# A mixture of experts whose first expert goes by tiles, and a last block without GpSimd's drain

## The diff under test

The engines take expert 0 of each mixture in tiles of 128 rows, with its own PSUM bank for each transpose; VectorE instead of ScalarE scales experts 0 to 2; GpSimd waits for each tile's answer instead of each expert's; and the last block is closed without GpSimd's drain. Counts of the semaphores are adapted by helpers (mark, by_vector, by_scalar, tiles), which give the count at which a tile or an expert is done. The core of the diff:

```diff
-    def run(self):
-
-        with self.nc.Block() as block:
+    def run(self, drain=True):
+
+        with self.nc.Block(no_gpsimd_drain=not drain) as block:
             for name in self.ENGINES:
...
-        plan2.run()
+
+        plan2.run(drain=False)
...
     ROWS, HIDDEN, REPLY = 0, 2, 4
+    TILE_BANKS = (0, 1, 6, 7)
     BUFFERS = 4
+    EARLY = 3
...
+    def mark(self, n, j=HT - 1):
+
+        if n < 0:
+            return 0
+        layer, e = divmod(n, EXPERTS)
+        return layer * (HT + EXPERTS - 1) + (j + 1 if e == 0 else HT + e)
+
+    def by_vector(self, n, j=HT - 1):
+
+        layer, e = divmod(n, EXPERTS)
+        return layer * (HT + self.EARLY - 1) + (j + 1 if e == 0 else HT + e)
+
+    def by_scalar(self, n):
+
+        if n < 0:
+            return 0
+        layer, e = divmod(n, EXPERTS)
+        return layer * (EXPERTS - self.EARLY) + max(0, e - self.EARLY + 1)
+
+    def tiles(self, n, j=HT - 1):
+
+        return n * HT + j + 1 if n >= 0 else 0
+
+    def former(self, n):
+
+        return n - 1 if n % EXPERTS == 1 else n - 2
...
+        def turn_tile(j):
+            pe.wait_ge(self.scaled, self.by_vector(begin, j) + CREDIT)
+            need(pe, self.rows_t, self.mark(begin - 1))
+            at = self.TILE_BANKS[j] * HALF
+            pe.transpose(ps[:, at:at + P], m["scaled"][:, 0, j * D:(j + 1) * D], ident).then_inc(self.rows_psum, 1)
+
+        def first_tile(j):
+            pe.wait_ge(self.rows_t, self.mark(begin, j) + CREDIT)
+            need(pe, self.hidden, self.mark(begin, j - 2) if j > 1 else self.mark(begin - 1))
+            at = (self.HIDDEN + j % 2) * HALF
+            pe.matmul(ps[:, at:at + P], m["w1"][:, 0, :], m["rows_t"][:, 0, j * P:(j + 1) * P], start=True,
+                      stop=True).then_inc(self.hidden_psum, 1)
+
+        def second_tile(j):
+            pe.wait_ge(self.hidden, self.mark(begin, j) + CREDIT)
+            need(pe, self.reply, self.tiles(begin, j - 2) if j > 1 else self.tiles(begin - 1))
+            at = (self.REPLY + j % 2) * HALF
+            pe.matmul(ps[:, at:at + D], m["hidden"][:, 0, j * P:(j + 1) * P], m["w2"][:, 0, :], start=True,
+                      stop=True).then_inc(self.reply_psum, 1)
+
...
-        transpose(0)
-        for e in range(EXPERTS):
+
+        for j in range(HT + 2):
+            if j < HT:
+                turn_tile(j)
+            if 1 <= j <= HT:
+                first_tile(j - 1)
+            if 2 <= j <= HT:
+                second_tile(j - 2)
+        transpose(1)
+        second_tile(HT - 1)
+        first(1)
+        second(1)
+        transpose(2)
+        for e in range(2, EXPERTS):
             first(e)
...
+        def copy_tile(j):
+            act.wait_ge(self.rows_psum, self.mark(begin, j) + CREDIT)
+            need(act, self.hidden_psum, self.mark(begin - 2))
+            at = self.TILE_BANKS[j] * HALF
+            act.copy(m["rows_t"][:, 0, j * P:(j + 1) * P], ps[:, at:at + P]).then_inc(self.rows_t, 1)
+
+        def hide_tile(j):
+            act.wait_ge(self.hidden_psum, self.mark(begin, j) + CREDIT)
+            need(act, self.reply_psum, self.mark(begin - 2))
+            at = (self.HIDDEN + j % 2) * HALF
+            act.activation(m["hidden"][:, 0, j * P:(j + 1) * P], ps[:, at:at + P], ACT.Relu, bias=m["b1"][:, 0:1]).then_inc(self.hidden, 1)
+
...
-        scale(0)
-        turn(0)
-        scale(1)
-        for e in range(EXPERTS):
+        copy_tile(0)
+        for j in range(HT):
+            if j + 1 < HT:
+                copy_tile(j + 1)
+            hide_tile(j)
+        turn(1)
+        hide(1)
+        turn(2)
+        scale(3)
+        for e in range(2, EXPERTS):
...
+        rows_of = lambda e: m["rows"][:, (begin + e) % self.BUFFERS, :, :]
+
+        def scale(e):
+            n, rows = begin + e, rows_of(e)
             dve.wait_ge(*self.arrived(n))
-
+            need(dve, self.rows_psum, self.mark(n - 2))
+            for j in range(HT):
+                last = dve.tensor_scalar(m["scaled"][:, e % 2, j * D:(j + 1) * D], rows[:, j, 0:D], rows[:, j, FACTOR:FACTOR + 1],
+                                         rows[:, j, SHIFT:SHIFT + 1], ALU.mult, ALU.add)
+                if e == 0 or j == HT - 1:
+                    last.then_inc(self.scaled, 1)
+
+        def keep(e):
+            dve.wait_ge(*self.arrived(begin + e))
+
+            rows = rows_of(e)
             dve.tensor_scalar(m["empty"][:, :], rows[:, :, NUMBER], 0.0, 2.0 * TOKENS, ALU.is_equal, ALU.mult)
             for j in range(HT):
                 dve.scalar_tensor_tensor(out=m["kept"][:, e % 2, j * D:(j + 1) * D], in0=m["b2"][:, e * D:(e + 1) * D],
                                          scalar=rows[:, j, GATE:GATE + 1], in1=rows[:, j, 0:D], op0=ALU.mult, op1=ALU.add)
             dve.drain()
             dve.scalar_tensor_tensor(out=m["home"][:, e, :], in0=m["empty"][:, :], scalar=-1.0, in1=rows[:, :, NUMBER], op0=ALU.add, op1=ALU.add)
-            need(dve, self.reply_psum, n + 1)
+
+        def answer(e):
+            n, rows = begin + e, rows_of(e)
+            if e > 0:
+                need(dve, self.reply_psum, self.mark(n))
             for j in range(HT):
-                last = dve.scalar_tensor_tensor(out=m["reply"][:, e, j * D:(j + 1) * D], in0=ps[:, at + j * D:at + (j + 1) * D],
-                                                scalar=rows[:, j, GATE:GATE + 1], in1=m["kept"][:, e % 2, j * D:(j + 1) * D],
-                                                op0=ALU.mult, op1=ALU.add)
-            last.then_inc(self.reply, 1)
+                at = (self.REPLY + j % 2) * HALF if e == 0 else (self.REPLY + e % 2) * HALF + j * D
+                if e == 0:
+                    need(dve, self.reply_psum, self.mark(n, j))
+                dve.scalar_tensor_tensor(out=m["reply"][:, e, j * D:(j + 1) * D], in0=ps[:, at:at + D],
+                                         scalar=rows[:, j, GATE:GATE + 1], in1=m["kept"][:, e % 2, j * D:(j + 1) * D],
+                                         op0=ALU.mult, op1=ALU.add).then_inc(self.reply, 1)
             dve.drain()
+
+        scale(0)
+        for e in range(EXPERTS):
+            if e == 0:
+                scale(1)
+            keep(e)
+            if 1 <= e < self.EARLY - 1:
+                scale(e + 1)
+            answer(e)
 
     def gpsimd(self, pool, layer):
 
         m = self.m
         pool.wait_ge(m["stored"][layer], 16 * BATCH)
         for e in range(EXPERTS):
-            need(pool, self.reply, layer * EXPERTS + e + 1)
             for j in range(HT):
+                pool.wait_ge(self.reply, self.tiles(layer * EXPERTS + e, j) + CREDIT)
                 pool.indirect_dma_start(out=m["answers"][layer], out_offset=bass.IndirectOffsetOnAxis(m["home"][:, e, j:j + 1], 0),
                                         in_=m["reply"][:, e, j * D:(j + 1) * D], in_offset=None, bounds_check=TOKENS - 1,
                                         oob_is_err=False).then_inc(self.sent, 16)
```

More of the change, by code:

```diff
@@ L949, in __init__ @@
         self.rows_psum, self.hidden_psum, self.reply_psum = plan.sems("tensor", "e_rows_psum e_hidden_psum e_reply_psum")
-        self.scaled, self.rows_t, self.hidden = plan.sems("scalar", "e_scaled e_rows_t e_hidden")
-        self.reply = plan.sem("vector", "e_reply")
+        self.rows_t, self.hidden, self.act_scaled = plan.sems("scalar", "e_rows_t e_hidden e_act_scaled")
+        self.scaled, self.reply = plan.sems("vector", "e_scaled e_reply")
         self.rows_in = [plan.dma_sem(f"e_rows_in{i}") for i in range(self.BUFFERS)]
@@ L966, in sync @@
             n = layer * EXPERTS + e
-            need(sp, self.scaled, n - self.BUFFERS + 1)
-            need(sp, self.reply, n - self.BUFFERS + 1)
+            need(sp, self.reply, self.tiles(n - self.BUFFERS))
+            need(sp, self.act_scaled, self.by_scalar(n - self.BUFFERS))
             sp.dma_start(m["rows"][:, n % self.BUFFERS, :, :].rearrange("p j d -> p (j d)"),
@@ L983, in tensor @@
             pe.wait_ge(m["weights_in"], 16 * 4)
+        def turn_tile(j):
[15 more added lines that the diff above has]
+                      stop=True).then_inc(self.reply_psum, 1)
         def transpose(e):
             n = begin + e
-            need(pe, self.scaled, n + 1)
-            need(pe, self.rows_t, n - 1)
+            if e < self.EARLY:
+                pe.wait_ge(self.scaled, self.by_vector(n) + CREDIT)
+            else:
+                pe.wait_ge(self.act_scaled, self.by_scalar(n) + CREDIT)
+            need(pe, self.rows_t, self.mark(self.former(n)))
             at = (self.ROWS + e % 2) * HALF
@@ L995, in first @@
             n = begin + e
-            need(pe, self.rows_t, n + 1)
-            need(pe, self.hidden, n - 1)
+            need(pe, self.rows_t, self.mark(n))
+            need(pe, self.hidden, self.mark(self.former(n)))
             pe.matmul(bank(ps, self.HIDDEN + e % 2), m["w1"][:, e, :], m["rows_t"][:, e % 2, :], start=True,
@@ L1002, in second @@
             n = begin + e
```

(29 more changed lines are left out.)

## The program it belongs to

```python
x = x + scan_layer(layernorm(x))          # state-space scan
x = x + mixture(layernorm(x))
x = x + conv_layer(layernorm(x))          # long convolution
x = x + mixture(layernorm(x))             # the same weights again

def mixture(inputs):                      # 4096 tokens of 128, 8 experts, C = 512
    logits = x @ Wr + br
    gate = max(softmax(logits)); idx = argmax
    pos = cumsum(mask) * mask; mask *= pos < C    # places past C are dropped
    dispatch = combine = gate * one_hot(idx) * one_hot(pos, C)
    expert_in = einsum('nd,nec->ecd', x, dispatch)
    h = relu(einsum('ecd,edf->ecf', expert_in, W1) + b1)
    eo = einsum('ecf,efd->ecd', h, W2) + b2
    return einsum('ecd,nec->nd', eo, combine)
```

## The kernel as it stood

| | |
|---|---|
| time, median of 3 | 536.01 us (535.42 to 536.49) |
| profiled execution, its time | 538.02 us |
| profiled execution, its span | 536.2 us |
| busy PE / DVE / ACT / POOL | 306.2 / 328.0 / 229.7 / 326.4 us |
| sends of mixture 1 (L1087, answers) | 32, mean 989 ns, 31.7 us |
| sends of mixture 2 (L1087, out) | 32, mean 985 ns, 31.5 us |
| rows read of an expert (L969) | 264.0 KB, 2.9 us from issue to landing |
| a send, from issue to landing in mixture 2 | 2.2 us |

### Its profile

One profiled execution on the slowest core, in us unless ns is written; L12 is line 12 of the kernel. 1 busy time (PEld: TensorE's weight loads), 2 busy tenths in 40 slices (PEclk: granted clock), 3 DMA queues, 4 the chain that ended last, 5 costly groups with the idle time before them and its releaser, 6 DMA issues.

```text
span 536.2 us, 5325 instructions
## 1 busy us (share of the span) xinstructions
PE 306.2 (57%) x1331; PEld 160.6 (30%) x1331; DVE 328.0 (61%) x769; ACT 229.7 (43%) x343; POOL 326.4 (61%) x233
## 2 busy tenths in 40 slices
PE   3978643667678659669610880047788394039400
PEld 2433210111213113148500550013666384025200
DVE  5386479999999999955410480073658945118500
ACT  2768973545565466321100770048465011049300
POOL 3032139899999999944774277544234864706772
PEclk9988876777987887785555796558899676559955
DMA  7003336500000000037123130050011202123100
GB/s 208 4 1 117 117 119 202 239 0 1 0 0 0 0 0 0 0 108 207 57 65 104 55 97 29 16 153 1 2 39 45 75 32 64 56 91 113 43 13 9
DMA packets 32148, 33.27 MB, mean 62 GB/s; under 512 B 5574, under 2 KB 25053, under 8 KB 32124
## 3 DMA queue, kind: packets, MB, share of 16 engines
q1 hardware_dynamic: 27228, 25.39, 16.0%
q0 software_dynamic: 4096, 6.90, 3.9%
q10 hardware_dynamic: 800, 0.71, 0.5%
HBM read 14.43 MB, written 20.19 MB: 65 GB/s over the span
## 4 chain that ended last, share of the span: by engine, by line
POOL 17%; issue 13%; PE 11%; DVE 5%; ACT 4%; DMA 4%; DVEq 1%; POOLq 0%; ACTq 0%; SPq 0%
POOL slots L901 7%; POOL answers L1087 4%; POOL out L1087 4%; PE ps L1285 2%; PE ps L927 2%; PE ps L1007 2%; PE ps L998 1%; PE ps L991 1%; ACT c_xn L1199 1%; ACT scaled L1029 1%; PE ps L1305 1%; PE ps L812 1%; POOL x L1263 1%; DMA slots<-x,put 1%; POOL c_v L1255 1%
## 5 line engine op out<-in xcount | busy, mean ns | idle before, releaser
L659 POOL TENSOR_TENSOR states<-states,c_rows 128x1024 f32<-128x1024 f32 x60 | 143.2, 2417 | 7.8 <-DVE states L674 7.8
L674 DVE TENSOR_TENSOR_SCAN states<-ps,inp 128x1024 f32<-128x1024 f32 x64 | 141.0, 2265 | 5.4 <-ACT ps L640 4.7
L640 ACT ACTIVATE ps<-ps,bias_p,scale_p 128x1024 f32<-128x1024 f32 x64 | 74.8, 1176 | 65.4 <-PE ps L570 65.2
L901 POOL DMA_INDIRECT slots<-x,put x64 | 62.5, 977 | 32.9 <-issue 18.3
L570 PE MATMUL ps<-stack,sel 96*128 (+1 forms) x128 | 47.4, 467 | 54.6 <-DVE states L674 48.6
L1087 POOL DMA_INDIRECT answers<-reply,home x32 | 31.7, 989 | 24.3 <-DVE reply L1074 15.5
L1087 POOL DMA_INDIRECT out<-reply,home x32 | 31.5, 985 | 24.2 <-DVE reply L1074 15.0
L581 PE MATMUL ps<-states,red 128*32 128x512 f32 x256 | 45.3, 803 | 0.5 <-POOL states L659 0.5
L570 PEld LDWEIGHTS ps<-stack,sel 96*128 96x128 bf16 x128 | 9.1, 103 | 104.4 <-DVE states L674 68.2
L1029 ACT ACTIVATE scaled<-rows 128x128 f32<-128x128 f32 x64 | 26.4, 485 | 31.8 <-DMA rows<-slots 31.8
L731 DVE BATCH_NORM_STATS2 stats<-x 128x6 f32<-128x128 f32 x96 | 19.6, 277 | 28.2 <-DMA x<-answers 27.8
(11 more groups left out here) (164 smaller groups left out, 607.7 us busy)
## 6 DMA issues: line engine op xcount, KB each, us to landing
slots<-zero SPq DMA_DIRECT2D x8, 528.0 KB
rows<-slots SPq DMA_DIRECT2D x16, 264.0 KB, 2.9
steps<-part SPq DMA_DIRECT2D x4, 768.0 KB, 3.2
stack<-steps SPq DMA_DIRECT2D x12, 256.0 KB, 4.2
x<-in_x SPq DMA_DIRECT2D x4, 512.0 KB, 5.0
answers<-x SPq DMA_DIRECT2D x4, 512.0 KB, 5.5
x<-answers SPq DMA_DIRECT2D x4, 512.0 KB, 6.2
out<-x SPq DMA_DIRECT2D x4, 512.0 KB, 3.2
```

What stands on the lines that cost most here:

```text
L640: act.activation(slot(u), slot(u), ACT.Exp, scale=m["scale_p"][:, group(u):group(u) + 1], bias=m["bias_p"][:, group(u):group(u) + 1]).then ...
L659: eng.tensor_tensor(h[:, u * SEQ:(u + 1) * SEQ], h[:, u * SEQ:(u + 1) * SEQ], c_rows[:, bass.ds(b * SEQ, SEQ)], ALU.mult).then_inc(done, 1)
L674: dve.tensor_tensor_scan(h[:, u * SEQ:(u + 1) * SEQ], slot(u), inp[:, bass.ds(b * SEQ, SEQ)], 0.0, ALU.mult, ALU.add).then_inc(scanned, 1)
L901: pool.indirect_dma_start(out=m["slots"][n // BATCH], out_offset=bass.IndirectOffsetOnAxis(m["put"][:, q, i:i + 1], 0), in_=m["x"][:, b * ...
```

## Forecast, written ahead of the run

GpSimd's 32 indirect sends, 1.29 us apiece, were taken to set each mixture's end, and its drain the kernel's end. 536.0 - 5 - 5 - 8 = 518 us; predicted 518.5 us, 8 times in 10 within 514.5 to 527.

## Timing with the edit

Faster: a run takes 3.0% less time than it did.

The kernel after takes 521.42 us in the median of ten (518.2 to 522.5), the kernel before, measured again with it, 536.96 (535.42 to 539.5). The ratio is 0.9697, with a 95% interval from 0.9672 to 0.9722: 14.9 to 17.6 us less. The profiled execution took 521.53 us and its span is 519.3 us. What lies beyond the span is 2.2 us, against 1.8 us before, so the span did not shrink by pushing work out of it.

The account below looks back on a forecast made before the run.

Parts of the forecast that it names:

- First send: In each mixture, GpSimd's first send waits only for its own tile and starts 5.8 us earlier, near 479.7 in the last.
- VectorE's twelve tile operations: Before the first answer VectorE scales eight tiles and keeps four, each at no more than 0.28 us: 3.4 us.
- TensorE would have the first tile ready sooner than VectorE: At expert 0's start, TensorE and ScalarE reach tile 0 before VectorE's 3.4 us are over, at a quarter of the sizes.
- Expert 1 too late by 1 us: Behind all expert 0 tiles, expert 1's answer misses the end of four sends by 1 us, leaving about 5 us gain.
- The way to slower: Small tiles prolong TensorE's low clock, GpSimd stops 7 us per mixture, drain time reappears: 538 us; slower had chance 0.03.
- The first mixture's gain reaches the end: The first mixture has the same shape and everything behind it waits for its sends, so it gives 5 us too.
- The drain: At the kernel's end, without GpSimd's 24.59 us drain the barrier closes about when the last send lands, 8 us earlier.
- The doubt that the work would go on behind the barrier: At the end, the drain's work might only move behind the barrier and still be timed: 526 us.
- The sum: Whole kernel: 536.0 less 5 and 5 for the mixtures and 8 for the drain gives 518 us.

## Afterwards

### Why the prediction was right

The measured outcome has two causes. The kernel's 32 sends home are a stream on GpSimd, 1.29 us apiece, which once it runs is held up only by a pause of at most 1 us, and the change starts each of the two streams 5.7 to 5.8 us earlier, of which 5.2 and 4.6 us reach the end of the mixture. And the last block no longer waits for GpSimd's drain, which gave 7.8 us. In the traces the stretch from rows landed to last send fell from 50.59 to 45.36 us in the first mixture and from 50.36 to 45.73 in the second, and the stretch from the last send to the end from 10.75 to 2.97: 17.6 us in sum. With the drain taken out of the old kernel and nothing else changed it took 529.6 us against 537.3; with the experts changed and the drain left in, 526.6. The forecast was right in its mechanism, stage by stage, and not by errors that cancel.

- **First send.** The prediction said that VectorE's twelve tile operations, 3.4 us, stand before the first answer, and that the send starts 5.8 us earlier. In the trace of the second mixture the first answer starts 3.42 us after the rows and the send starts 4.67 us after them, where it took 10.36: 5.7 us. The forecast held that TensorE would have the first tile ready sooner than VectorE; it did, by little: its product ended at 473.9 (ends of matmuls are modelled) and the answer started at 474.02. That the tiles are needed for it was seen when expert 0 went whole through TensorE and ScalarE again, with VectorE's scaling kept: the first send came 9.3 us after the rows, and the kernel took 528.2 us. Whether the tiles would do it with ScalarE still scaling was not run.
- **Expert 1 too late by 1 us.** The forecast took off 1 us a mixture because expert 1 comes behind all tiles of expert 0. Measured: GpSimd's pause before expert 1 is 1.30 us in the second mixture and 0.77 in the first, where 0.30 is usual. So 1.0 and 0.5 us are given back, and the mixtures gain 4.6 and 5.2 us where 5 and 5 were forecast. When GpSimd waited for all of expert 0's answers the kernel took 523.4 us, the pause was gone, and of a delay of 2.15 us in the first send 1.3 us stayed in the second mixture. The way to slower that the forecast named, small tiles at TensorE's low clock and a pause of 7 us, came true only in its beginning: TensorE did begin the tiles at the lower level (granted clock 0.50 in the first 3 us after the rows), and the pause was longer than usual by only the 1.0 and 0.5 us.
- **The first mixture's gain reaches the end.** The forecast held that everything behind the first mixture waits for its sends. The stretch between the mixtures, with the fetch of x and the convolution, took 130.61 us before and 130.37 after, so all 5.2 us went through.
- **The drain.** 8 us were forecast, 7.8 were found, twice: with the drain the stage from last send to end is 10.75 and 10.78 us, without it 2.93 to 3.02 in four kernels. The doubt that the work would go on behind the barrier and be timed all the same was wrong: the measured time exceeds the span by 1.8 to 2.0 us with the drain and by 1.9 to 2.3 us without it. In the times the drain gave 7.7 us in the old kernel but only 5.2 in the new one (526.6 against 521.4); the profiles put that difference into stages that the change does not touch, and why those were shorter is open.
- **The sum.** 18 us were forecast, 15.5 are the difference of the medians, 14.9 to 17.6 the interval of the ratio. The terms are right to half a microsecond each, 17.6 in sum. Of the 2.1 us between that and the medians, 0.7 us lies in stages that the change does not touch: the first mixture's rows landed 0.98 us later in the profiled execution of the kernel after, and the stretch between the mixtures was 0.24 us shorter. Over six kernels with the same work up to there, the landing of these rows varies from 291.9 to 294.9 us without any order, so I take it for variation between executions; with one profile of each kernel that is argued and not shown. Another 0.4 us lies beyond the span, and 1.0 us comes from the kernel before, whose profiled execution was slower than its median. The end itself, 521.4 for 518.5, is also 1 us higher because the kernel before took 537.0 this time and not the 536.0 that the forecast started from.

### What to carry to other kernels

Where a serial stream ends a stage (here 32 sends of 1.29 us), look at the time from the stage's input to the stream's first element; here, splitting only the first item finely shortened that from 9.3 to 4.7 us, and the rest could stay coarse because the second item came at most 1 us too late for the stream. Look at the second item too: it comes behind all of the first item's tiles, and it gave back those 0.5 to 1 us. And look at what follows the last useful event: the end of the span less the last landing, here 536.2 - 527.7 = 8.5 us, is time in which nothing is computed. Here the drain could go because SyncE already waits for the same transfers to land; what else such a drain guards no run here shows.

### What the runs showed of the hardware

GpSimd's drain behind indirect sends ends long after the sends. In the kernel before, the last send's record ended at 526.4, its data had landed by about 527.7, and the drain went on to 535.7; where no indirect DMA stands before it, at the end of the first block, the drain's record is 1.75 us long. What it does in those 8 us no trace shows.

TensorE's granted clock rose at different moments of the same work. These are windows of the kernel after and of the one with the drain put back, which differ only in that drain, at the end (stretch, length, busy time of PE, PEld, DVE, ACT, POOL, then PEclk, DMA share, GB/s). First the kernel after: 3 to 5 us after the rows of the first mixture, then 3 to 5 and 5 to 7 us after those of the second:

```profile
297.87:299.87 2.00, 2.00 (x14) 2.00 (x14) 1.07 (x5) 1.09 (x4) 0.37 (x1) 0.68 0.00 0
473.60:475.60 2.00, 2.00 (x12) 2.00 (x11) 1.04 (x4) 0.89 (x4) 0.33 (x1) 0.50 0.00 0
475.60:477.60 2.00, 1.61 (x8) 1.42 (x8) 0.88 (x4) 0.77 (x2) 1.65 (x2) 0.73 0.09 33
```

With the drain put back, 3 to 5 and 5 to 7 us after the rows of the first mixture, then 3 to 5 us after those of the second:

```profile
296.34:298.34 2.00, 2.00 (x11) 2.00 (x11) 1.03 (x4) 0.89 (x4) 0.37 (x1) 0.50 0.00 0
298.34:300.34 2.00, 1.55 (x10) 0.95 (x8) 1.37 (x6) 0.82 (x2) 1.62 (x2) 1.00 0.09 33
471.58:473.58 2.00, 2.00 (x14) 1.81 (x13) 1.13 (x5) 1.07 (x4) 0.34 (x1) 0.79 0.00 0
```

In the first 3 us after the rows all four stand at the lower level (0.50, that is 1.2 of 2.4 GHz), after 13 to 18 us in which TensorE did nothing. Between 3 and 5 us it has risen most in the second mixture with the drain put back (0.79 in the mean), then in the first mixture of the kernel after (0.68); the other two are still at 0.50, and in the next 2 us the first mixture with the drain has 1.00 and the second of the kernel after 0.73. GpSimd's pause before expert 1 has the same order: 0.70, 0.77, 1.03 and 1.30 us; and so has the stretch from rows to last send: 45.24, 45.36, 45.63 and 45.73 us. VectorE's answer for expert 1 waits for TensorE in the second mixture of the kernel after (0.49 us). So the clock is the likely reason why the same code varies by half a microsecond here; four mixtures in one order support that and do not prove it.

In a row of them, VectorE scaled a tile of 128x128 in 2.14/8 = 0.27 us (kernel after), where ScalarE took 1.65/4 = 0.41 us (kernel before).
